# Four graph layers on eight cores: new owners for normalisations and splits, a new order of all engines, one group of idle products

**Trace summary.** How to read it: one execution, slowest core, us unless ns; L and a number is a source line. 1 busy time by engine, 2 the same in 40 slices (tenths; PEclk the granted TensorE clock), 3 DMA queues, 4 the chain that set the end, 5 groups by cost and what they waited for, 6 DMA issues and landing times.

```text
span 136.6 us, 3369 instructions; the slowest of 8 cores (134.8 to 136.6 us)
## 1 busy us (share of the span) xinstructions
PE 127.8 (94%) x1119; PEld 115.7 (85%) x1119; DVE 115.8 (85%) x404; ACT 91.5 (67%) x249; POOL 76.1 (56%) x154
## 2 busy tenths in 40 slices
PE   5986699899999999999999999999999999999980
PEld 5974689898889697896878869797999999999970
DVE  1698698889999998879899999998788889967993
ACT  3062735388799999799899997982462843683430
POOL 2215177609799579112254969571818789667700
PEclk9999869999999999999999999999999999999998
DMA  3698799640000000000000000000000000101113
GB/s 129 204 285 254 216 298 258 55 37 0 5 2 0 2 5 2 0 0 5 0 0 0 10 0 5 0 0 0 0 5 0 0 5 0 38 15 65 43 38 115
DMA packets 7500, 7.16 MB, mean 52 GB/s; under 512 B 694, under 2 KB 7356, under 8 KB 7484
## 3 DMA queue, kind: packets, MB, share of 16 engines
q1 hardware_dynamic: 7484, 6.95, 18.6%
HBM read 5.90 MB, written 1.05 MB: 51 GB/s over the span
## 4 chain that ended last, share of the span: by engine, by line
PE 85%; DMA 6%; SPq 4%; DVE 1%; ACT 1%; issue 1%; DVEq 0%
PE work L871 52%; PE work L857 15%; PE work L960 6%; PE work L975 6%; DMA adj_n<-in_adj 6%; PE work L948 2%; SPq L336 2%; PE work L983 1%; PE work L919 1%; SPq L330 1%; PE work L884 1%; SPq L339 1%; ACT xt_hl L476 1%; DVE spare L844 1%; SPq L332 0%
## 5 line engine op out<-in xcount | busy, mean ns | idle before, releaser
L509 ACT ACTIVATE heads<-heads,s_neg 128x256 f32<-128x256 f32 x64 | 31.7, 503 | 0.6 <-POOL s_neg L393 0.6
L739 DVE CUSTOM_DVE_ANT_0 heads<-work,adj_n 128x256 f32<-128x256 f32 x64 | 23.4, 418 | 2.2 <-PE work L960 2.0
L871 PE MATMUL work<-w_h,xt_hl 128*128 128x256 f32 (+1 forms) x144 | 19.5, 283 | 0.0
L871 PEld LDWEIGHTS work<-w_h,xt_hl 128*128 128x128 f32 x144 | 17.8, 189 | 0.1
L476 ACT ACTIVATE xt_hl<-work 128x512 fp32r<-128x512 f32 x12 | 7.0, 594 | 16.1 <-PE work L857 15.9
L871 PE MATMUL work<-w_v,xt_hl 128*128 128x384 f32 (+1 forms) x96 | 17.3, 325 | 0.1
L857 PE MATMUL work<-ident,heads 128*128 128x128 f32 x128 | 17.3, 274 | 0.0
L857 PEld LDWEIGHTS work<-ident,heads 128*128 128x128 f32 x128 | 14.3, 140 | 1.4 <-issue 1.0
L871 PEld LDWEIGHTS work<-w_v,xt_hl 128*128 128x128 f32 x96 | 14.7, 194 | 0.7 <-DVE w_v L636 0.3
L393 POOL TENSOR_SCALAR s_neg<-s_top 128x2 f32<-128x2 f32 x32 | 7.2, 227 | 12.0 <-DVE s_top L739 12.0
L871 PE MATMUL work<-left_hl,adj_hl 128*128 128x258 f32 (+1 forms) x96 | 13.2, 284 | 0.0
(11 more groups left out here) (140 smaller groups left out, 300.4 us busy)
## 6 DMA issues: line engine op xcount, KB each, us to landing
x_even<-in_x SPq DMA_DIRECT2D x4, 256.0 KB, 6.1
adj_n<-in_adj SPq DMA_DIRECT2D x4, 256.0 KB, 7.9
heads<-in_L_gnn_Wk SPq DMA_DIRECT2D x4, 256.0 KB, 8.7
out_x<-x_even SPq DMA_DIRECT2D x8, 128.0 KB, 1.8
edge_rows<-in_L_gnn_bk SPq DMA_DIRECT2D x3, 128.0 KB, 6.8
heads<-in_L_gnn_W_v SPq DMA_DIRECT2D x1, 256.0 KB, 3.0
heads<-in_L_gnn_Wv SPq DMA_DIRECT2D x1, 256.0 KB, 5.9
heads<-in_L_gnn_Wq SPq DMA_DIRECT2D x1, 256.0 KB, 8.0
```

Of the source, the lines that this page charges most:

```text
L509: last = nc.scalar.activation(row_slot(g, h)[:, at], row_slot(g, h)[:, at], ACT.Exp, bias=s_neg[:, g, h, r:r + 1], accum_out=s_sum[:, g, r ...
L739: last = nc.vector.tensor_tensor_reduce(row_slot(g, h)[:, r * N:(r + 1) * N], scores_ps(g, h)[:, r * N:(r + 1) * N], adj_n[:, g, r, :], SC ...
L871: last = nc.tensor.matmul(dst[:, r], lhs(p, k, r), rhs(q, k, r), start=begins, stop=ends)
```

**Timings so far.**

| what | value |
|---|---|
| device time, median of 3 runs (range) | 138.96 us (138.82 to 138.98) |
| time of the profiled execution | 138.37 us |
| its span on the slowest core (core 3; the others 134.8 to 136.4) | 136.6 us |
| TensorE busy | 127.8 us (94%) |
| VectorE busy | 115.8 us (85%) |
| ScalarE busy | 91.5 us (67%) |
| GpSimd busy | 76.1 us (56%) |
| mean granted clock, core 3 / core 5 / the others | 0.984 / 0.996 / 1.000 |

**Task.**

```python
h = jnp.maximum(_layernorm(x, axis=-1), 0.0)
x = x + _L0_gnn_ref(h, adj, W_qk, W_v)            # softmax over nodes of sum(q k^T * adj), times v
h = jnp.maximum(_layernorm(x, axis=-1), 0.0)
x = x + _L1_gnn_ref(h, adj, adj, Wq, bq, Wk, bk, Wv, bv, Wo, bo, 256)   # 8 heads, scores * 2 adj, softmax
h = jnp.maximum(_layernorm(x, axis=-1), 0.0)
x = x + _L2_gnn_ref(h, adj, W, b)                 # adj @ (h W + b) / neighbours
h = jnp.maximum(_layernorm(x, axis=-1), 0.0)
x = x + _L3_gnn_ref(h, adj, Wv, bv, aw, ab, Wk, bk)   # two hops of a row-normalised adj * exp(leaky_relu(...))
```

**Change tried.**

`DUE` and `FIRST_BANK` have new numbers in all their rows. The owners of the sixteen normalisations (four per graph) go from nine on VectorE and seven on GpSimd to six on ScalarE, four on VectorE and six on GpSimd; owners of splits, copies and bias additions change too. The loads begin with the 128 columns of `w_qk`; the second graph's features are now loaded ahead of the first adjacency. The idle products before were 24 ahead of the first step of `ON_TENSOR` and 2 ahead of the fifth; now they are 32 ahead of the first. The code of the steps is unchanged. A normalisation on ScalarE has one more small GpSimd instruction, which multiplies the mean by the reciprocal deviation.

```diff
 DUE = {
-    "load_x": (0, 580, 824, 1328), "load_w": (165, 903, 982, 745, 1170, 2407, 2644, 2565, 2723),
-    "stats0": (313, 893, 1137, 1721), "load_wqk": (330,), "moments0": (391, 971, 1268, 1866),
-    "load_adj": (415, 1249, 1091, 2486), "rstd0": (424, 1047, 1404, 1939), "norm0": (539, 1203, 1624, 2155),
...
+    "load_wqk": (0,), "load_x": (85, 415, 903, 2407), "load_w": (250, 1012, 1091, 1170, 745, 824, 2723, 2565, 2486),
+    "stats0": (398, 792, 1216, 2751), "moments0": (476, 870, 1294, 2850), "rstd0": (509, 902, 1567, 2882),
+    "load_adj": (580, 1328, 1249, 2644), "split_hi": (613, 1671, 1534, 1483, 1127, 1160, 3121, 3916, 3019),
+    "norm0": (663, 1019, 1679, 2999), "split_lo": (701, 1845, 1601, 1704, 1332, 1473, 3227, 4086, 3385),
...
 }
 OWNER = {
-    "norm0": "VVVV", "split_hi": "VSSSSSSVS", "split_lo": "VVVVGGGGV", "adj_t": "SSSS", "adj_hi": "SSSS",
-    "adj_lo": "VGGG", "qk0": "SSSS", "norm1": "VVGG", "k1": "SSVS", "q1": "SVSS", "v1": "SVSV", "x1_bias": "GGGG",
-    "pt": "SVSVSSSSSVSVVVSSSVSSSVVVSVSVSSSS", "s_wide": "GGGG", "r": "SSSV", "c_hi": "VSSS", "c_lo": "VGGG",
-    "x2_bias": "GGGV", "norm2": "GGVV", "norm3": "VGGG", "alpha": "GGVG", "alpha_hi": "SSSS", "alpha_lo": "GGGG",
-    "xw1": "SSVS", "xw0": "SVSS", "y1_hi": "VSSS", "xw0_bias": "VGGV", "y1_lo": "GGVV",
+    "split_hi": "VVVSVVSVS", "norm0": "GGSG", "split_lo": "VGVGGVGGG", "adj_t": "SSVS", "adj_hi": "SSSS",
+    "adj_lo": "GVVV", "qk0": "SVSV", "norm1": "VSVG", "k1": "SSSV", "q1": "SSSS", "v1": "SSSV", "x1_bias": "VGVG",
+    "pt": "SVSVSSSSVSSVSVVVSVSSSSVVSSSSSVSS", "s_wide": "GGGG", "r": "VSSV", "c_hi": "VVVV", "c_lo": "VGGG",
+    "x2_bias": "VGVG", "norm2": "VGGS", "norm3": "SSVS", "xw1": "SVSS", "alpha": "GGGV", "alpha_hi": "SSVS",
+    "alpha_lo": "VGGG", "y1_hi": "SSSS", "y1_lo": "GVVV", "xw0": "SSSS", "xw0_bias": "GGGV",
 }
...
-IDLE = (24, 0, 0, 0, 2)
+IDLE = (32,)
```

More of the change, by code:

```diff
@@ L39 @@
-    "w_exp": (1579, 2563, 2627, 3911), "vrow_mm": (1631,), "w_prob": (1689, 2642, 2766, 4270),
[7 rows of a table removed]
[L47 to L62, removed]
[3 rows of a table removed]
-    "h_lo": (7509, 8329, 8992, 10372), "u2_ml": (7805, 8467, 9113, 10498), "u_hi": (7875, 8535, 9181, 10566),
[7 rows of a table removed]
@@ L74 @@
-    "e_relu": (9681, 10231, 11488, 11771), "e_exp": (9767, 10356, 11575, 11857), "alpha": (9839, 10433, 11644, 11929),
-    "alpha_hi": (9973, 10665, 11717, 12063), "alpha_lo": (10073, 10906, 11790, 12137),
[7 rows of a table removed]
-    "x_out": (11705, 11306, 12055, 12263, 12596, 12817, 12941, 12974),
-    "store": (11753, 11353, 12103, 12310, 12644, 12865, 12989, 13034),
+    "load_wqk": (0,), "load_x": (85, 415, 903, 2407), "load_w": (250, 1012, 1091, 1170, 745, 824, 2723, 2565, 2486),
+    "stats0": (398, 792, 1216, 2751), "moments0": (476, 870, 1294, 2850), "rstd0": (509, 902, 1567, 2882),
@@ new lines @@
+    "load_adj": (580, 1328, 1249, 2644), "split_hi": (613, 1671, 1534, 1483, 1127, 1160, 3121, 3916, 3019),
[3 rows of a table added]
+    "load_bqk": (982,), "adj_hi": (1031, 1841, 1943, 3384), "v0_ml": (1116, 1620, 2137, 4027),
+    "adj_lo": (1193, 2258, 2100, 3525), "qk0": (1209, 1737, 2270, 4145), "bias_turn": (1232,),
+    "near_mm": (1275, 1853, 2336, 4228), "bias_cols": (1282,), "vrow_mm": (1357,), "w_own": (1380, 2049, 2443, 4375),
+    "load_edge": (1407,), "w_all": (1452, 2115, 2514, 4518), "w_max": (1568, 2160, 2620, 4694),
@@ new lines @@
+    "w_exp": (1612, 2206, 2666, 4826), "w_prob": (1705, 2319, 2817, 4939), "x1": (1769, 2364, 2865, 4984),
[7 rows of a table added]
+    "masked": (3022, 3396, 3106, 3175, 3654, 3585, 3782, 4177, 4727, 4795, 4625, 4541, 5225, 5141, 5657, 5436, 6043,
+        5838, 6389, 6171, 6978, 6789, 7047, 6720, 7214, 7412, 7541, 7284, 7823, 7907, 8045, 7975),
+    "neg": (3107, 3586, 3601, 3368, 3772, 3756, 4226, 4262, 4812, 4880, 4710, 4626, 5346, 5226, 5786, 5538, 6128,
+        5923, 6510, 6256, 7063, 6919, 7149, 6805, 7299, 7497, 7626, 7369, 7908, 8028, 8168, 8152),
@@ new lines @@
+    "exp": (3173, 3610, 3708, 3437, 3930, 4029, 4465, 4319, 5206, 4937, 5036, 4679, 5403, 5304, 5839, 5645, 6152,
+        5947, 6534, 6370, 7139, 6991, 7237, 6834, 7336, 7530, 7727, 7629, 8364, 8114, 8463, 8266), "orow": (3303,),
+    "heads_turn": (3658, 3748, 3839, 3615, 4143, 4186, 4774, 4683, 5492, 5365, 5407, 5114, 5535, 5450, 6160, 5827,
+        6394, 6532, 6686, 6881, 7359, 7221, 7402, 7179, 7982, 7897, 7940, 7812, 8602, 8272, 8687, 8644),
+    "x1_bias": (4444, 3617, 3949, 5080),
+    "pt": (4417, 4085, 4127, 3723, 4223, 4271, 4890, 4778, 5598, 5549, 5501, 5294, 5597, 5539, 6536, 5983, 6468,
+        6595, 6786, 6943, 7434, 7482, 7481, 7352, 8066, 7970, 8018, 7875, 8671, 8366, 8818, 8866),
@@ new lines @@
+    "edge_shares": (4411,), "edge_weights": (4511,), "s_inv": (4609, 5966, 7609, 8634),
+    "s_wide": (4642, 6000, 7643, 8667), "r_turn": (4816, 6117, 7855, 8825), "r": (4879, 6251, 7923, 8887),
+    "context": (5157, 5261, 6013, 6777, 7492, 7596, 8169, 8958), "c": (5375, 6918, 8113, 9182),
+    "c_hi": (5504, 7115, 8267, 9310), "x2_mm": (5620, 7264, 8410, 9397), "c_lo": (5726, 7166, 8317, 9360),
+    "x2_ml": (5965, 7444, 8506, 9541), "x2": (6111, 7627, 8574, 9609), "stats2": (6240, 7746, 8650, 9729),
@@ new lines @@
+    "x2_bias": (6306, 7703, 8792, 9686), "moments2": (6373, 7891, 8776, 9807), "rstd2": (6406, 7924, 8859, 9840),
+    "norm2": (6655, 8044, 8975, 9951), "h_hi": (6732, 8212, 9092, 10065), "h_lo": (6857, 8447, 9250, 10145),
[9 rows of a table added]
+    "e_relu": (9709, 10318, 11486, 11892), "xw1": (9788, 10702, 11672, 12416), "e_exp": (9886, 10446, 11613, 11979),
+    "alpha": (9958, 10518, 11685, 12047), "alpha_hi": (10119, 10667, 11834, 12120),
[6 rows of a table added]
+    "hid": (11459, 11558, 12008, 12184, 12589, 12751, 12893, 12944),
+    "x_out": (11598, 11756, 12108, 12335, 12640, 12860, 12983, 13017),
@@ L85 @@
+    "store": (11646, 11804, 12156, 12383, 12688, 12907, 13031, 13076),
 }
 OWNER = {
-    "norm0": "VVVV", "split_hi": "VSSSSSSVS", "split_lo": "VVVVGGGGV", "adj_t": "SSSS", "adj_hi": "SSSS",
-    "adj_lo": "VGGG", "qk0": "SSSS", "norm1": "VVGG", "k1": "SSVS", "q1": "SVSS", "v1": "SVSV", "x1_bias": "GGGG",
-    "pt": "SVSVSSSSSVSVVVSSSVSSSVVVSVSVSSSS", "s_wide": "GGGG", "r": "SSSV", "c_hi": "VSSS", "c_lo": "VGGG",
-    "x2_bias": "GGGV", "norm2": "GGVV", "norm3": "VGGG", "alpha": "GGVG", "alpha_hi": "SSSS", "alpha_lo": "GGGG",
@@ L94 @@
+    "alpha_lo": "VGGG", "y1_hi": "SSSS", "y1_lo": "GVVV", "xw0": "SSSS", "xw0_bias": "GGGV",
 }
 FIRST_BANK = {
[L98 to L101, removed]
[3 rows of a table removed]
+    "turn0": (0, 0, 7, 7), "adj_turn": (1, 0, 6, 0), "v0_mm": (2, 4, 2, 0), "bias_turn": (1,), "vrow_mm": (1,),
@@ L105 @@
+    "turn1": (0, 2, 3, 0), "q1_mm": (7, 3, 2, 7), "k1_mm": (4, 5, 4, 4), "v1_mm": (0, 4, 5, 7),
+    "scores": (7, 4, 5, 6, 6, 0, 1, 2, 6, 7, 3, 2, 3, 4, 7, 6, 6, 1, 2, 3, 4, 5, 2, 1, 3, 0, 5, 6, 0, 6, 5, 4),
+    "heads_turn": (5, 6, 7, 7, 4, 6, 3, 2, 1, 2, 0, 0, 6, 3, 6, 5, 5, 3, 3, 3, 3, 4, 6, 2, 7, 3, 0, 7, 2, 2, 7, 3),
[3 rows of a table added]
 }
```

**Predicted.** TensorE was taken to bound the kernel. The terms +1.6 (later start) - 0.4 (idle products dropped) - 1.85 + 0.7 (adjacency wait) - 0.5 (clock) gave about -0.45 us, so 138.5 us, between 137.3 and 139.8 us.

**Effect.** The kernel now needs 4.1% more time.

| | before | after |
|---|---|---|
| device time, median (range), 4 runs each | 138.89 us (137.83 to 138.98) | 143.55 us (142.35 to 144.36) |
| time of the profiled execution / its longest span | 138.37 / 136.6 us | 144.36 / 142.6 us |
| spans of the eight cores | 134.8 to 136.6 us | 134.7 to 142.6 us |

The ratio is 1.0409, 95% interval 1.0337 to 1.0481. Ratios leave out executions in which one die (four of the eight cores) was the longer one at a lower clock, here two of the four of the changed kernel, while the medians hold them all (143.55 / 138.89 = 1.034). The forecast was 138.5 us, between 137.3 and 139.8.

The account below looks back on a forecast made before the run.

Parts of the forecast that it names:

- TensorE bounds this kernel: From 30 to 130 us TensorE is busy nearly throughout; owners and orders count only in the first 30 us and behind its last product.
- The first turn is put off by 0.5 us of issue and 0.3 us of work: Head: issuing 128 weight columns first and the first normalisation on GpSimd put off the first turn by 0.5 and 0.3 us.
- The group of 32 idle products ends at about 8.1 us: Head: at 0.205 us each they end at about 8.1 us, against 6.5 for 24; real work starts 1.6 us later.
- The new order covers the wait for the second adjacency, less 0.7 us: Between first near product and second adjacency: ready work covers the 1.85 us wait, but about 0.7 us of waiting is kept.
- Without that gap the clock stays: Slowest core, behind the second adjacency's wait: full clock in place of 0.66, worth some 1 us, counted as 0.5.
- The forecast's way to the other side: Later second adjacency and later start add up: TensorE waits 1.8 us in place of 0.7, time 139.6 us; slower 0.35.

**Why the prediction was wrong.**

The main cause: in the changed kernel TensorE stands still for 1.8 to 3.0 us ahead of its first turn (the first transposes of normalised features) on the six of eight cores where the first graph's features come late. Its clock then falls to half for about 3.4 us on most of those (five of six in one profiled execution, three of six in another), and on nearly all that lost it a second wait of 1.75 us near 25 to 28 us takes it again, for 3.4 to 7 us. The slowest core of the profiled execution, at 142.6 us, fell 7.9 us behind a core of the same execution that kept its clock (134.7 us): 2.6 us by the later first turn, 3.8 us in the two stretches at half clock, 1.5 us by the longer waits ahead of the second layer. Lateness alone is cheap: in another execution of the changed kernel two cores began the first turn at 9.80 and 9.86 us; the one that kept its clock needed 135.5 us, the one that lost it 139.9. With only the load of w_qk moved back behind the features and w_v the kernel took 138.9 us beside 139.3 before (ratio 0.9985); with only the first normalisation back on VectorE, 139.4 us (1.0029). Either one is enough, as both shorten the same wait. The old kernel with just the new head (w_qk first, the first normalisation on GpSimd, 32 idle products) took 140.8 us beside 138.8 (1.0185).

Point by point:

- TensorE bounds this kernel, so owners and orders count only where it stands still or does idle products: this was right. Cores at full clock took 134.7 to 135.6 us in the profiled execution of the changed kernel and 134.8 to 136.4 before. The new orders from 35 us on are neither gain nor loss that these runs can tell.
- The first turn is put off by 0.5 us of issue and 0.3 us of work: this is the step that failed. The issue was 0.5 us later, but the landing was 1.1 to 2.6 us later on six cores (first statistics at 5.25 to 6.72 us, before 3.41 to 4.18). The normalisation on GpSimd took 1.1 to 2.2 us in place of 0.73, not 1.1, and has one more small instruction ahead of it. The first turn came at 8.5 to 11.2 us in place of 6.4 to 7.1.
- The group of 32 idle products ends at about 8.1 us: this was mis-sized too. It took 5.1 to 6.6 us, so it ended at 6.6 to 8.2 us. I had multiplied the mean of 24 products, 0.205 us, though in the trace they start 0.21 us apart at first and 0.11 us apart later. A group that was to hide the wait ended 0.9 to 3.0 us ahead of the first turn.
- The new order covers the wait for the second adjacency, less 0.7 us: this was right, and even better, with no wait there on the slowest core.
- Without that gap the clock stays, worth some 1 us on the slowest core: this was right for its place (15 to 20 us at 1.00, 0.66 before), and missed that the new wait stands where the same thing happens. I had the row for it: a wait of 1.85 us followed by 0.66.
- The forecast's way to the other side had later loads and a later start, at 139.6 us, but no fallen clock. So the sum had no term for what cost most: the clock that falls behind the wait, 3.8 us on the slowest core.

The second wait is part of the price. It stands in the changed order on every core (0.73 to 0.79 us at its shortest); in the old order the turn of the second layer, near 23 us, stood behind more ready work, and TensorE waited for it on no core. Where it is longest, the VectorE normalisation ran beside GpSimd's addition of bias rows (`bk_row`). Core 7 of the changed kernel, both engines:

```profile
26.51 0.72 POOL L389 TENSOR_TENSOR bk_row<-edge_rows 128x256 f32<-128x256 f32 x1
26.58 1.60 DVE L670 TENSOR_SCALAR spare<-x_odd,moments,rstd 128x256 f32<-128x256 f32 x2 [0.23 <-POOL rstd L402]
27.31 0.72 POOL L390 TENSOR_TENSOR bk_row<-bk_row,edge_rows 128x256 f32<-128x256 f32 x1
```

and core 6:

```profile
22.35 0.73 DVE L670 TENSOR_SCALAR spare<-x_odd,moments,rstd 128x256 f32<-128x256 f32 x2
...
25.09 0.74 POOL L389 TENSOR_TENSOR bk_row<-edge_rows 128x256 f32<-128x256 f32 x1 [2.77 <-DMA edge_rows<-in_L_gnn_bk]
```

The two VectorE instructions took 1.60 us on core 7 and 0.73 on core 6, where GpSimd still waited for the bias rows to land. So a core that is late at its first turn gets there when the rows have arrived, and meets the addition. Over the 48 cores of the six profiles with this order the pair took 1.60 us on the 19 where the addition began just ahead of it, 1.14 to 1.15 us on four where it began within it, and 0.73 to 0.74 us on the other 25. The Trainium skill ("SBUF — State Buffer", section "SBUF: two separate sides") says that VectorE and GpSimd share one pair of SBUF ports, and that between a GpSimd instruction and a VectorE one that also uses the pair, such as one in a two-port mode, the first to start holds it for the whole instruction; these rows agree. That moving the bias addition away would remove the second wait was not tried. Nor was it isolated how much of the late landing is due to w_qk itself and how much to the other loads close behind: the run with only that load moved, to third place, shows that the order of these three is enough, as the second features stayed ahead of the first adjacency there.

Why the same wait costs the clock on one core and not on its neighbour stays open. In the profiled executions a wait of 1.65 us was followed by a fall on one core and by none on others, and one of 2.54 us left the clock at 1.00; behind each of the seven that were longer (2.61 to 2.98 us) it fell.

**What to carry to other kernels.**

Read a change of load order by where the first consumer's data lands on every core, not by the issue slots: half a microsecond of issue cost 1.1 to 2.6 of landing on six of eight cores, and the slowest of eight cores sets the time. Price a wait on TensorE with the clock that follows it: here each fall took 1.7 or 3.4 us of clock on top of a wait of 1.7 to 3.0 us, and it happened on some cores and not on others, so one core's trace doesn't tell it. If idle products are to bridge a wait, measure where the group ends, and size it for the core whose data comes last; and when a step changes its engine, read what stands ahead of it in the new engine's list.

**What the runs showed of the hardware.**

The clock has two levels in the windows of 1 us, 1.00 and 0.50 (2.4 and 1.2 GHz), with values between only where it changes within the window. Each fall in these profiles took 1.7 us of clock, which at 0.50 is about 3.4 us of time, but for two second ones of the changed kernel that took twice that (cores 5 and 7). The Trainium skill ("TensorE: Matmul & The Clock Gate", section "Part 1: The HAM clock gate (the "warmup" mystery)") describes a gate with these two levels, which halves the clock of a TensorE that has been idle; the rows agree.

The idle products themselves show a phase that the granted clock of the profile doesn't. Windows of the line of idle products, core 0 of the changed kernel (busy PE and PEld with counts, granted clock, DMA share, GB/s), and the same products in two stretches, up to 3.9 us and from 5.2 us on (duration min/median/max ns, first and last start):

```profile
3.00:4.00 1.00, 1.00 (x7) 1.00 (x6) 1.00 0.59 193
...
5.00:6.00 1.00, 1.00 (x12) 1.00 (x10) 1.00 1.05 304
```

```profile
L893 PE MATMUL work<-ident x11: 421/421/476, 1.6 to 3.7; 128*128 128x128 f32 x11
L893 PE MATMUL work<-ident x14: 272/272/273, 5.0 to 6.4; 128*128 128x128 f32 x14
```

The counts include products that run over the edge of a window, so the spacing is read from the starts: 11 products start from 1.6 to 3.7 us, 0.21 us apart, and 14 from 5.0 to 6.4 us, 0.11 apart, though all windows say 1.00. On core 7 the slow spacing went on until about 7 us. That is why one group took 5.1 us on one core and 6.6 on another, and why a mean over a shorter group foretold neither. By the same page of the Trainium skill the slow level is the one that TensorE starts from, which fits the first rows; no column of this profile shows it.
